# Windowed attention of two blocks: the first block's attention output token-major, turned by TensorE

## Chip, cores and metric

One core of one Trainium2 chip runs the whole program. The metric is the device time in microseconds of one execution. Three executions of the kernel before took 7315.06, 7320.16 and 7320.90 us; the median, 7320.16 us, is what the changed kernel is compared with.

## What is computed

A float32 image batch x of 32 x 56 x 56 x 96 goes through two transformer blocks with attention in windows. The first (called swin in the code) has 7 x 7 windows shifted by 3, 12 heads of 8 channels, cosine attention with a learned bias and a mask, and normalises after each residual branch. The second (plain) has 8 x 8 windows and 6 heads; the change doesn't touch it. Of the first block this matters here:

```python
attn = softmax(einsum('whqd,whkd->whqk', q, k) / clip(norms) / tau + bias + mask)
out = einsum('whqk,whkd->whqd', attn, v)          # 49 queries, 49 keys, 8 channels a head
out = out.transpose(0, 2, 1, 3).reshape(-1, 49, 96) @ proj_w + proj_b
x = shortcut + layernorm(out)                     # eps 1e-5
x = x + layernorm(gelu(x @ fc1_w + fc1_b) @ fc2_w + fc2_b)
```

## The kernel before, in words

`swin_block` goes over 256 groups of 8 windows (4 pairs of windows, 392 tokens). Each engine runs its own `body(g, phase)`, a fixed hand-written list of steps, once per group; a step names the group it works on relative to g, so `mix(-1, 0)` is pair 0 of the group before, and up to seven groups are under way at once. `run_groups` unrolls 56 bodies in a hardware loop. Nothing but the written order and semaphore waits decides when a step runs: an engine takes its steps strictly in the written order, and a step that waits holds up all that stand behind it.

The places that the change and the prediction speak of are these.

- **psP**, one PSUM bank. `turn_probs(d, p, part)` on PE (L479) turns three pairs of heads of the exponentials into it, and `copy_turned` on ACT (L622) copies them to `probT`. There are 8 such turns in a group, and each must wait until the copy of the turn ahead of it is done.
- **psO**, one PSUM bank, holds the attention output. `mix(d, p)` (L493) makes it feature-major: the values of two heads, spread over 32 columns, are the stationary operand, and the turned exponentials, 49 columns, move. One pair takes 12 matmuls in three bands of 32 output rows; a float32 matmul stands in the trace as two records, so 24 records. After pairs 1 and 3 come 6 more matmuls (L497) with `sum_heads`, which add up the exponentials of two pairs.
- ACT turns the sums into reciprocals with a logarithm and an exponential (`log_totals` L635, `invert_totals` L640), and DVE multiplies (`normalise`, L759) into `mixedT`, which `project` (L504) reads.
- **Dense bank C** (of three PSUM banks A, B, C in `psM`). `project(-2, C)` writes the projection of 4 pairs; ACT squares it (`square_y`, L687); DVE sums the squares (`sum_y`, L772) and then copies the projection with its gain (`read_y`, L766), which frees the bank. The next to write it is `hidden(-3, 0, C)` (L444), the first third of the MLP's first layer; it waits for `read_y`. After it `keys(2, C)` and `key_norms(2, C)` use the bank.
- POOL adds the epsilon (L891) and takes the power -1/2 (L897); DVE's `residual` (L782) then makes `x1` in four instructions, one to a pair.

## Time and profile before

| | us |
|---|---|
| median of 3 executions | 7320.16 |
| span of the profiled execution | 7322.4 |
| PE busy in the span | 7021.7 (96%) |
| DVE busy | 6310.8 (86%) |
| ACT busy | 6294.8 (86%) |
| POOL busy | 5480.1 (75%) |

For the profiled execution no time of its own is given beside its span; the span lies 2.2 us above the median of the three runs. About the first 4430 us are the first block. Busy time of PE is a weak sign by itself, since matmuls overlap and their ends are modelled: what a stretch of PE costs is better read as the distance from its first start to the first start of the next stretch, and so it is read throughout.

### The profile page before, as it was taken

What the parts mean: (1) busy time and instruction counts of PE and PEld (TensorE: products, weight loads), DVE (VectorE), ACT (ScalarE), POOL (GpSimd) and SP (SyncE); (2) the same over time, 40 slices, a digit from 0 to 9 for tenths busy, and PEclk for the clock granted to TensorE, in tenths of its full rate; (3) what the DMA queues carried; (4) which work ended last, traced back from release to release, by engine and by line L of the source; (5) the groups of instructions that cost most, each with busy time, mean ns of one, the idle gap of its engine ahead of it and who ended that gap; (6) DMA issues with size and microseconds to landing.
All of it is one profiled execution on the core that took longest, in us unless ns stands there. A gap on an engine that the chain in (4) does not pass through costs nothing. (4 is left out here: it accounts for less than half of the span.)

```text
span 7322.4 us, 312543 instructions
## 1 busy us (share of the span) xinstructions
PE 7021.7 (96%) x110894; PEld 5453.8 (74%) x110894; DVE 6310.8 (86%) x13114; ACT 6294.8 (86%) x11444; POOL 5480.1 (75%) x6349
## 2 busy tenths in 40 slices
PE   6999999999999999999999995999999999999998
PEld 4777777777777777777777774777777777777777
DVE  5888888888888888888888885888888888888886
ACT  5999999999998999999999995877887877877877
POOL 3777777777777777777777775777777777777776
PEclk9999999999999999999999997999999999999999
DMA  0111111111111111111111111111111111111111
GB/s 21 29 30 30 30 29 30 29 29 30 30 30 29 30 30 29 30 30 30 29 30 30 30 26 27 44 44 44 44 44 44 44 44 43 44 44 44 45 44 36
DMA packets 367610, 252.62 MB, mean 34 GB/s; under 512 B 271816, under 2 KB 347336, under 8 KB 366152
## 3 DMA queue, kind: packets, MB, share of 16 engines
q1 hardware_dynamic: 366154, 233.04, 12.4%
q8 instruction: 934, 15.30, 0.9%
q14 instruction: 522, 4.28, 0.2%
HBM read 78.64 MB, written 77.07 MB: 21 GB/s over the span
## 5 line engine op out<-in xcount | busy, mean ns | idle before, releaser
L879 POOL TENSOR_TENSOR swin_score<-swin_score,swin_top 113x588 f32<-113x588 f32 x1024 | 1203.1, 1175 | 744.2 <-DVE swin_top L751 743.5
L622 ACT ACTIVATE swin_probT<-swin_ps_probs 128x339 f32<-128x339 f32 x2048 | 922.0, 450 | 198.7 <-PE swin_ps_probs L479 177.4
L479 PE MATMUL swin_ps_probs<-swin_ident,swin_prob 113*128 113x113 f32 x6144 | 991.8, 270 | 6.7 <-ACT swin_probT L622 6.7
L1564 POOL TENSOR_TENSOR plain_prob<-plain_prob,plain_inv_total 128x384 f32<-128x384 f32 x784 | 634.4, 830 | 450.1 <-DVE plain_inv_total L1477 450.1
L479 PEld LDWEIGHTS swin_ps_probs<-swin_ident,swin_prob 113*128 113x128 f32 x6144 | 667.9, 141 | 355.1 <-issue 320.7
L746 DVE TENSOR_TENSOR swin_score<-swin_ps_scores,swin_bias_tab 113x588 f32<-113x588 f32 x1024 | 777.9, 760 | 175.1 <-PE swin_ps_scores L469 173.8
L751 DVE TENSOR_REDUCE swin_top<-swin_score 113x12 f32<-113x588 f32 x1024 | 769.0, 751 | 0.2
L628 ACT ACTIVATE swin_prob<-swin_score 113x588 f32<-113x588 f32 x1024 | 719.0, 702 | 5.8 <-POOL swin_score L879 2.9
L782 DVE SCALAR_TENSOR_TENSOR swin_x<-swin_y,swin_y_rstd,swin_x_res 98x96 f32<-98x96 f32 x1024 | 601.7, 645 | 0.8 <-POOL swin_y_rstd L897 0.7
L1289 PE MATMUL plain_ps_dense<-plain_w_fc,plain_hid 128*128 128x96 f32 x4704 | 589.1, 275 | 2.2 <-ACT plain_hid L1362 2.2
L493 PEld LDWEIGHTS swin_ps_mixed<-swin_probT,swin_v_heads 128*32 128x32 f32 x24576 | 422.3, 109 | 222.2 <-issue 145.7
L469 PE MATMUL swin_ps_scores<-swin_k_heads,swin_q_hat 32*64 32x196 f32 (+1 forms) x12288 | 577.8, 347 | 4.6 <-DVE swin_score L746 4.6
L562 PE MATMUL swin_ps_dense<-swin_w_fc,swin_hid 128*98 128x96 f32 x6144 | 577.5, 251 | 1.2 <-ACT swin_hid L699 1.2
L493 PE MATMUL swin_ps_mixed<-swin_probT,swin_v_heads 128*32 128x49 f32 x24576 | 562.8, 210 | 1.7 <-ACT swin_probT L622 1.0
L1289 PEld LDWEIGHTS plain_ps_dense<-plain_w_fc,plain_hid 128*128 128x128 f32 x4704 | 561.4, 193 | 3.2 <-ACT plain_hid L1362 3.0
L562 PEld LDWEIGHTS swin_ps_dense<-swin_w_fc,swin_hid 128*98 128x98 f32 x6144 | 559.6, 168 | 1.5 <-ACT swin_hid L699 1.5
L1362 ACT ACTIVATE plain_hid<-plain_ps_dense,plain_b_fc 128x512 f32<-128x512 f32 x588 | 404.1, 687 | 172.9 <-PE plain_ps_dense L1209 154.9
L1248 PE MATMUL plain_ps_probs<-plain_ident,plain_prob 128*128 128x128 f32 x2352 | 413.6, 285 | 107.5 <-ACT plain_probT L1350 88.8
L1248 PEld LDWEIGHTS plain_ps_probs<-plain_ident,plain_prob 128*128 128x128 f32 x2352 | 263.8, 142 | 327.1 <-issue 298.9
L885 POOL TENSOR_TENSOR swin_x_res<-swin_x_in,swin_res_row 98x384 f32<-98x384 f32 x256 | 256.2, 1001 | 291.2 <-DVE swin_x L782 235.6
L1443 DVE TENSOR_TENSOR plain_score<-plain_ps_scores,plain_top 128x384 f32<-128x384 f32 x784 | 437.2, 558 | 26.8
L1350 ACT ACTIVATE plain_probT<-plain_ps_probs 128x384 f32<-128x384 f32 x784 | 382.4, 488 | 79.3 <-PE plain_ps_probs L1248 71.5
(188 smaller groups left out, 20880.6 us busy)
## 6 DMA issues: line engine op xcount, KB each, us to landing
swin_k_heads<-swin_k_hat SPq DMA_DIRECT2D x1024, 36.8 KB
plain_x_in<-between_blocks SPq DMA_DIRECT2D x784, 48.0 KB, 2.2
plain_k_heads<-plain_k_hat SPq DMA_DIRECT2D x392, 96.0 KB, 2.1
out_dram<-plain_x SPq DMA_DIRECT2D x784, 48.0 KB
swin_x_in<-in_x SPq DMA_DIRECT2D x224, 136.5 KB
between_blocks<-swin_x SPq DMA_DIRECT2D x224, 136.5 KB
swin_x_in<-in_x SPq DMA_DIRECT2D x224, 19.5 KB
between_blocks<-swin_x SPq DMA_DIRECT2D x224, 19.5 KB
```

What stands on the lines that cost most here:

```text
L479: last = nc.tensor.transpose(psP[:, n * QT:(n + 1) * QT], prob[0:QT, p, 2 * hp:2 * hp + 2, :].rearrange('p h k -> p (h k)'), ident[0:QT, 0 ...
L493: last = nc.tensor.matmul(psO[32 * band:32 * band + 32, first:first + WIN], v_heads[:, (phase + d) % 4, 2 * p + half, band, n, :], probT[: ...
L562: last = nc.tensor.matmul(psM[0:TT, bank, p * DIM:(p + 1) * DIM], hid[:, c, p * TT:(p + 1) * TT], w_fc2[:, c, :], start=c == 0, stop=c == ...
L622: nc.scalar.activation(to, psP[:, 0:3 * QT], ACT.Copy).then_inc(did['probT'], 1)
L628: nc.scalar.activation(prob[0:QT, p, :, 0:WIN], score[0:QT, p % 2, :].rearrange('p (h k) -> p h k', k=WIN), ACT.Exp).then_inc(did['prob'], 1)
L746: nc.vector.tensor_tensor(score[0:QT, p % 2, :].rearrange('p (b n) -> p b n', b=BANDS), psS[0:QT, :, 0:BC], kind, ALU.add).then_inc(did['s ...
L751: nc.vector.tensor_reduce(top[0:QT, p % 2, :], score[0:QT, p % 2, :].rearrange('p (h k) -> p h k', k=WIN), AX.X, ALU.max).then_inc(did['to ...
L782: last = nc.vector.scalar_tensor_tensor(x1[:, p, :], y[:, p, :], y_rstd[:, p:p + 1], x_res[:, (phase + d) % 4, p, :], ALU.mult, ALU.add)
L879: nc.gpsimd.tensor_tensor(view, view, bcast(top[0:QT, p % 2, :], 2, WIN), ALU.subtract).then_inc(did['shifted'], 1)
L1248: last = nc.tensor.transpose(psP[:, hp * QT:(hp + 1) * QT], prob[0:QT, p, 2 * hp:2 * hp + 2, :].rearrange('p h k -> p (h k)'), ident[0:QT, ...
L1289: last = nc.tensor.matmul(psM[0:TT, bank, p * DIM:(p + 1) * DIM], hid[:, c, p * TT:(p + 1) * TT], w_fc2[:, c, :], start=c == 0, stop=c == ...
L1564: nc.gpsimd.tensor_tensor(pair, pair, bcast(inv_total[0:QT, p // 2, p % 2 * heads:(p % 2 + 1) * heads], 2, WIN), ALU.mult).then_inc(did['p ...
```

## The change

Only the first block changes.

- **mix** has its operands exchanged. The turned exponentials are now the stationary operand, 32 and 17 query columns at a time, and 18 columns of values move: 16 channels of a pair of heads and 2 columns of ones, which give the sums of the exponentials. A pair takes 24 matmuls (48 records) into four column places of 32 output rows; the sum matmuls are gone.
- **scale_mixed** on DVE (one per group) takes the reciprocal of 48 sums and scales the output into `mixed`, token-major. **turn_mixed** on PE, 4 matmuls with identity columns into psP, makes it feature-major, and **copy_mixed** on ACT copies it to `mixedT`. The logarithms, exponentials and `normalise` go.
- The epsilons stand in an extra column of the squares, so POOL's two additions go; the sums run over 97 columns instead of 96.
- The first residual is made in two passes: POOL's `scale_y` multiplies by the power, one instruction of 98 x 384, and DVE adds, one instruction of 98 x 384, instead of four on DVE.
- The order changes on all four engines.

PE, in the middle of a body, from the turn of pair 1, second part (L479 of before, L480 of after), to the turn of pair 2, second part. L504 and L507 are `project`, L548 and L551 turn x1, L562 and L565 are the MLP's output, L500 is `turn_mixed`. Before:

```order
L476 REGISTER_ALU
L479 MATMUL swin_ps_probs<-swin_ident,swin_prob 128x113 x3
L504 MATMUL swin_ps_dense<-swin_w_proj,swin_mixedT 98x96 x4
L455 REGISTER_ALU
L548 MATMUL swin_ps_dense<-swin_ident,swin_x1 96x98 x4
L476 REGISTER_ALU
L479 MATMUL swin_ps_probs<-swin_ident,swin_prob 128x113 x3
L562 MATMUL swin_ps_dense<-swin_w_fc2,swin_hid 98x96 x12
L476 REGISTER_ALU
L479 MATMUL swin_ps_probs<-swin_ident,swin_prob 128x113 x3
```

After:

```order
L475 REGISTER_ALU
L480 MATMUL swin_ps_probs<-swin_ident,swin_prob 128x113 x3
L454 REGISTER_ALU
L551 MATMUL swin_ps_dense<-swin_ident,swin_x1 96x98 x4
L498 REGISTER_ALU
L500 MATMUL swin_ps_probs<-swin_ident,swin_mixed 96x98 x4
L565 MATMUL swin_ps_dense<-swin_w_fc2,swin_hid 98x96 x12
L480 MATMUL swin_ps_probs<-swin_ident,swin_prob 128x113 x3
L507 MATMUL swin_ps_dense<-swin_w_proj,swin_mixedT 98x96 x4
L475 REGISTER_ALU
L480 MATMUL swin_ps_probs<-swin_ident,swin_prob 128x113 x3
```

`turn_mixed` has come in behind the turn of x1, and `project` has moved from ahead of the turn of x1 to behind the MLP's output and one more turn of the exponentials.

ACT, the same part of the body, from the logarithm of the norms (L676, L674) on. L687 and L685 are `square_y`, L622 and L626 `copy_turned`, L628 and L632 exponentials, L638 is `copy_mixed`. Before:

```order
L676 ACTIVATE swin_sq_norm<-swin_sq_norm 96x784
L693 ACTIVATE swin_x1T_high<-swin_ps_dense 96x392
L687 ACTIVATE swin_y_sq<-swin_ps_dense 98x384
L618 REGISTER_ALU
L622 ACTIVATE swin_probT<-swin_ps_probs 128x339
L681 ACTIVATE swin_sq_norm<-swin_sq_norm 96x784
L626 REGISTER_ALU
L628 ACTIVATE swin_prob<-swin_score 113x12x49
L618 REGISTER_ALU
L622 ACTIVATE swin_probT<-swin_ps_probs 128x339
```

After:

```order
L674 ACTIVATE swin_sq_norm<-swin_sq_norm 96x784
L691 ACTIVATE swin_x1T_high<-swin_ps_dense 96x392
L638 ACTIVATE swin_mixedT<-swin_ps_probs 96x14x4x7
L679 ACTIVATE swin_sq_norm<-swin_sq_norm 96x784
L630 REGISTER_ALU
L632 ACTIVATE swin_prob<-swin_score 113x12x49
L622 REGISTER_ALU
L626 ACTIVATE swin_probT<-swin_ps_probs 128x339
L630 ISA
L632 ACTIVATE swin_prob<-swin_score 113x12x49
L685 ACTIVATE swin_y_sq<-swin_ps_dense 98x4x96
```

`square_y` has moved behind a copy of turned exponentials and two exponentials, and `copy_mixed` stands where it stood.

DVE, from the low part of x1 (L841, L835) to the bias of the second pair's scores (L746, L741). L772 and L769 are `sum_y`, L766 and L763 `read_y`. Before:

```order
L841 TENSOR_TENSOR swin_x1T_low<-swin_ps_dense,swin_x1T_high 96x392
L772 TENSOR_REDUCE swin_y_var<-swin_y_sq 98x4
L766 TENSOR_TENSOR swin_y<-swin_ps_dense,swin_gain1 98x384
L824 REGISTER_ALU
L825 SCALAR_TENSOR_TENSOR swin_k_hat<-swin_qk,swin_inv_tau,swin_sq_norm 96x392
L791 TENSOR_TENSOR swin_z<-swin_ps_dense,swin_row_fc2 98x384
L744 REGISTER_ALU
L746 TENSOR_TENSOR swin_score<-swin_ps_scores,swin_bias_tab 113x588
```

After:

```order
L835 TENSOR_TENSOR swin_x1T_low<-swin_ps_dense,swin_x1T_high 96x392
L818 REGISTER_ALU
L819 SCALAR_TENSOR_TENSOR swin_k_hat<-swin_qk,swin_inv_tau,swin_sq_norm 96x392
L785 TENSOR_TENSOR swin_z<-swin_ps_dense,swin_row_fc2 98x384
L769 TENSOR_REDUCE swin_y_var<-swin_y_sq 98x4
L763 TENSOR_TENSOR swin_y<-swin_ps_dense,swin_gain1 98x384
L739 REGISTER_ALU
L741 TENSOR_TENSOR swin_score<-swin_ps_scores,swin_bias_tab 113x588
```

`sum_y` and `read_y` have moved behind the keys' scaling and the read of the MLP's output.

The diff, cut to its core and with 16 spaces of indent taken off:

```diff
+    V = 2 * D + 2
...
-        v_heads = sb('v_heads', [128, 4, WINDOWS, BANDS, HB, 32])
+        v_heads = sb('v_heads', [128, 4, WINDOWS, HP, V])
         score = sb('score', [128, 2, SC])
         top = sb('top', [128, 2, heads])
         prob = sb('prob', [128, PAIRS, heads, HALF])
         probT = sb('probT', [128, PAIRS, HP, QT])
-        inv_total = sb('inv_total', [DIM, 2 * TT])
...
+        inv_total = sb('inv_total', [128, PAIRS * HP, 2])
+        mixed = sb('mixed', [128, PAIRS, DIM])
...
+    nc.vector.memset(psO[32:HALF, 0:PAIRS * HP * V], 1.0)
+    for odd in range(2):
+        for buffer in range(4):
+            ones = v_heads[odd * HALF:odd * HALF + WIN, buffer, :, :, 2 * D + odd]
+            nc.vector.memset(ones.rearrange('r w n -> r (w n)'), 1.0)
...
+            if p == 2 and part == 0:
+                pe.wait_ge(did['mixedT'], upto(g + d - 1))
...
             pe.wait_ge(did['v_heads'], upto(g + d))
             pe.wait_ge(did['probT'], upto(g + d, 2 * p + 1, 2 * PAIRS))
-            if p % 2 == 0:
-                mg, ms = before(g + d, p, 2)
-                pe.wait_ge(did['mixedT'], upto(mg, ms // 2, 2))
-            for half in range(2):
-                first = p % 2 * TT + half * WIN
-                for n in range(HB):
-                    for band in range(BANDS):
-                        last = nc.tensor.matmul(psO[32 * band:32 * band + 32, first:first + WIN], v_heads[:, (phase + d) % 4, 2 * p + half, band, n, :], probT[:, p, band * HB + n, half * HALF:half * HALF + WIN], start=n == 0, stop=n == HB - 1)
-            if p % 2 == 1:
-                for n in range(HB):
-                    for band in range(BANDS):
-                        last = nc.tensor.matmul(psO[32 * band:32 * band + 32, SUMS:SUMS + 2 * TT], sum_heads[:, n, :], all_windows(probT[:, p - 1:p + 1, band * HB + n, 0:WIN]), start=n == 0, stop=n == HB - 1)
+            pe.wait_ge(did['mixed'], upto(g + d - 1))
+            for hp in range(HP):
+                for half in range(2):
+                    for a, b in ((0, 32), (32, WIN)):
+                        out = psO[half * HALF + a:half * HALF + b, (p * HP + hp) * V:(p * HP + hp + 1) * V]
+                        last = nc.tensor.matmul(out, probT[:, p, hp, half * HALF + a:half * HALF + b], v_heads[:, (phase + d) % 4, 2 * p + half, hp, :], start=True, stop=True)
             last.then_inc(did['mixed_made'], 1)
...
+    def turn_mixed(d):
+        if exists(g + d, groups):
+            pe.wait_ge(did['mixed'], upto(g + d))
+            pe.wait_ge(did['probT'], upto(g + d + 1, 3, 2 * PAIRS))
+            for p in range(PAIRS):
+                last = nc.tensor.matmul(psP[0:DIM, p * TT:(p + 1) * TT], mixed[0:QT, p, :], both_windows, start=True, stop=True)
+            last.then_inc(did['mixed_turned'], 1)
+
     def project(d, bank):
         if exists(g + d, groups):
-            pe.wait_ge(did['mixedT'], upto(g + d, 1, 2))
+            pe.wait_ge(did['mixedT'], upto(g + d))
...
     turn_probs(-1, 1, 1)
+    free(('xT', 2), ('q_read', 1), ('hid', -4, 1, CHUNKS), ('x1T_low', -4))
+    turn_x1(-3, A)
+    turn_mixed(-2)
+    free(('sq_norm', 1), ('v_heads', 1), ('hid', -4, 2, CHUNKS), ('fc2_read', -5))
+    output(-4, B)
+    turn_probs(-1, 2, 0)
     free(('sq_norm', 1), ('k_read', 1), ('hid', -4, 0, CHUNKS), ('proj_read', -3))
     project(-2, C)
-    free(('xT', 2), ('q_read', 1), ('hid', -4, 1, CHUNKS), ('x1T_low', -4))
-    turn_x1(-3, A)
-    turn_probs(-1, 2, 0)
-    free(('sq_norm', 1), ('v_heads', 1), ('hid', -4, 2, CHUNKS), ('fc2_read', -5))
-    output(-4, B)
     turn_probs(-1, 2, 1)
     mix(-1, 1)
     scores(0, 1)
...
-    def log_totals(d, h):
-        if exists(g + d, groups):
-            act.wait_ge(did['mixed_made'], upto(g + d, 2 * h + 1, PAIRS))
-            mg, ms = before(g + d, 2 * h + 1, 2)
-            act.wait_ge(did['mixedT'], upto(mg, ms // 2, 2))
-            nc.scalar.activation(inv_total[:, :], psO[0:DIM, SUMS:SUMS + 2 * TT], ACT.Ln).then_inc(did['log_total'], 1)
-
-    def invert_totals(d, h):
-        if exists(g + d, groups):
-            act.wait_ge(did['log_total'], upto(g + d, h, 2))
-            nc.scalar.activation(inv_total[:, :], inv_total[:, :], ACT.Exp, scale=-1.0).then_inc(did['inv_total'], 1)
+    def copy_mixed(d):
+        if exists(g + d, groups):
+            act.wait_ge(did['mixed_turned'], upto(g + d))
+            act.wait_ge(did['proj_made'], upto(g + d - 2))
+            nc.scalar.activation(in_tiles(mixedT[0:DIM, parity(d), :]), in_windows(psP[0:DIM, 0:NT]), ACT.Copy).then_inc(did['mixedT'], 1)
...
     copy_turned(-1, 1, 1)
     log_norms(1)
     high_x1(-3, A)
-    square_y(-2, C)
-    copy_turned(-1, 2, 0)
+    copy_mixed(-2)
     invert_norms(1)
     exponentials(-1, 3)
+    copy_turned(-1, 2, 0)
+    exponentials(0, 0)
+    square_y(-2, C)
     copy_turned(-1, 2, 1)
-    exponentials(0, 0)
-    log_totals(-1, 0)
-    invert_totals(-1, 0)
     copy_turned(-1, 3, 0)
...
-    log_totals(-1, 1)
     spread_values(2, B)
     copy_turned(0, 0, 1)
-    invert_totals(-1, 1)
...
-    def normalise(d, h):
-        if exists(g + d, groups):
-            dve.wait_ge(did['inv_total'], upto(g + d, h, 2))
-            dve.wait_ge(did['proj_made'], upto(g + d - 2))
-            quarters = slice(h * COLS // 2, (h + 1) * COLS // 2)
-            out = in_tiles(mixedT[0:DIM, parity(d), :])[:, quarters]
-            nc.vector.tensor_tensor(out, in_windows(psO[0:DIM, 0:2 * TT]), in_windows(inv_total[:, :]), ALU.mult).then_inc(did['mixedT'], 1)
+    def scale_mixed(d):
+        if exists(g + d, groups):
+            dve.wait_ge(did['mixed_made'], upto(g + d, PAIRS - 1, PAIRS))
+            dve.wait_ge(did['mixed_turned'], upto(g + d - 1))
+            made = psO[0:QT, 0:PAIRS * HP * V].rearrange('p (n c) -> p n c', c=V)
+            nc.vector.reciprocal(inv_total[0:QT, :, :], made[:, :, 2 * D:V]).then_inc(did['inv_total'], 1)
+            dve.wait_ge(did['inv_total'], upto(g + d))
+            out = mixed[0:QT, :, :].rearrange('p w (n o d) -> p (w n) o d', o=2, d=D)
+            nc.vector.tensor_tensor(out, made[:, :, 0:2 * D].rearrange('p n (o d) -> p n o d', d=D), bcast(inv_total[0:QT, :, :], 3, D), ALU.mult).then_inc(did['mixed'], 1)
...
     def residual(d):
         if exists(g + d, groups):
-            dve.wait_ge(did['y_rstd'], upto(g + d))
-            dve.wait_ge(did['proj_read'], upto(g + d))
+            dve.wait_ge(did['y_scaled'], upto(g + d))
             dve.wait_ge(did['x_res'], upto(g + d))
             dve.wait_ge(did['x1_turned'], upto(g + d - 1))
             dve.wait_ge(did['x1_res'], upto(g + d - 1))
-            for p in range(PAIRS):
-                last = nc.vector.scalar_tensor_tensor(x1[:, p, :], y[:, p, :], y_rstd[:, p:p + 1], x_res[:, (phase + d) % 4, p, :], ALU.mult, ALU.add)
-            last.then_inc(did['x1'], 1)
+            nc.vector.tensor_tensor(x1[:, :, :], y[:, :, :], x_res[:, (phase + d) % 4], ALU.add).then_inc(did['x1'], 1)
...
-    normalise(-2, 1)
     floor_norms(1)
     greatest(-1, 3)
     add_bias(0, 0)
     low_x(2)
     greatest(0, 0)
     low_x1(-3, A)
+    scale_k(1)
+    read_z(-4, B)
     sum_y(-2)
     read_y(-2, C)
-    scale_k(1)
-    read_z(-4, B)
     add_bias(0, 1)
-    normalise(-1, 0)
     greatest(0, 1)
     scale_q(1)
     sum_z(-4)
@@ -861,6 +853,7 @@
     read_q(2, A)
     greatest(0, 2)
     residual(-2)
+    scale_mixed(-1)
     add_bias(0, 3)
...
-    def epsilon_y(d):
+    def rstd_y(d):
         if exists(g + d, groups):
             pool.wait_ge(did['y_var'], upto(g + d))
-            pool.wait_ge(did['y_rstd'], upto(g + d - 1))
-            nc.gpsimd.tensor_tensor(y_eps[:, :], y_var[:, :], epsilon[:, :], ALU.add).then_inc(did['y_eps'], 1)
-
-    def rstd_y(d):
-        if exists(g + d, groups):
-            pool.wait_ge(did['y_eps'], upto(g + d))
-            pool.wait_ge(did['x1'], upto(g + d - 1))
-            nc.gpsimd.tensor_tensor(y_rstd[:, :], y_eps[:, :], half_power[:, :], ALU.pow).then_inc(did['y_rstd'], 1)
+            pool.wait_ge(did['y_scaled'], upto(g + d - 1))
+            nc.gpsimd.tensor_tensor(y_rstd[:, :], y_var[:, :], half_power[:, :], ALU.pow).then_inc(did['y_rstd'], 1)
+
+    def scale_y(d):
+        if exists(g + d, groups):
+            pool.wait_ge(did['proj_read'], upto(g + d))
+            pool.wait_ge(did['y_rstd'], upto(g + d))
+            nc.gpsimd.tensor_tensor(y[:, :, :], y[:, :, :], bcast(y_rstd[:, :], 2, DIM), ALU.mult).then_inc(did['y_scaled'], 1)
...
-    epsilon_z(-5)
     shift(0, 0)
     rstd_z(-5)
     norm_z(-5)
     residual_x1(-3)
     square_z(-4)
-    epsilon_y(-2)
+    rstd_y(-2)
     shift(0, 1)
-    rstd_y(-2)
+    scale_y(-2)
     gain_z(-4)
```

## Rows read from the trace of the kernel before

**Rows 1.** Windows view, 2000 to 3000 us: length, then busy us of PE, PEld, DVE, ACT, POOL.

```profile
2000.00:3000.00 1000.00, 996.92 (x16745) 756.38 (x16744) 887.70 (x1479) 930.81 (x1775) 770.66 (x827) 0.99 0.11 30
```

**Rows 2.** Timeline of PE, one group: start, length, line, out<-in, shapes, records.

```profile
2000.79 0.45 PE L479 MATMUL swin_ps_probs<-swin_ident,swin_prob 113*128 113x113 f32 x3
...
2001.66 0.55 PE L493 MATMUL swin_ps_mixed<-swin_probT,swin_v_heads 128*32 128x49 f32 x24
2002.14 0.51 PE L479 MATMUL swin_ps_probs<-swin_ident,swin_prob 113*128 113x113 f32 x3
2002.49 0.85 PE L504 MATMUL swin_ps_dense<-swin_w_proj,swin_mixedT 97*98 97x96 f32 x8
2003.18 0.50 PE L548 MATMUL swin_ps_dense<-swin_ident,swin_x 98*96 98x98 f32 x4
2003.52 0.46 PE L479 MATMUL swin_ps_probs<-swin_ident,swin_prob 113*128 113x113 f32 x3
2003.81 2.24 PE L562 MATMUL swin_ps_dense<-swin_w_fc,swin_hid 128*98 128x96 f32 x24
2005.89 0.46 PE L479 MATMUL swin_ps_probs<-swin_ident,swin_prob 113*128 113x113 f32 x3
2006.27 0.55 PE L493 MATMUL swin_ps_mixed<-swin_probT,swin_v_heads 128*32 128x49 f32 x24
...
2007.42 0.56 PE L469 MATMUL swin_ps_scores<-swin_k_heads,swin_q_hat 32*64 32x196 f32 x12
2007.91 0.51 PE L479 MATMUL swin_ps_probs<-swin_ident,swin_prob 113*128 113x113 f32 x3
2008.19 0.42 PE L444 MATMUL swin_ps_dense<-swin_x1T_high,swin_w_fc_high 96*128 96x392 f32 x1
...
2010.87 0.42 PE L444 MATMUL swin_ps_dense<-swin_xT_high,swin_w_qk_high 96*96 96x392 f32 x1
...
2014.20 0.94 PE L521 MATMUL swin_ps_dense<-swin_w_qkv,swin_xT 128*49 128x48 f32 x32
2015.07 0.56 PE L469 MATMUL swin_ps_scores<-swin_k_heads,swin_q_hat 32*64 32x196 f32 x12
...
2017.57 0.45 PE L479 MATMUL swin_ps_probs<-swin_ident,swin_prob 113*128 113x113 f32 x3
```

**Rows 3.** Timeline of PE in the second block, values of one group and what follows.

```profile
5006.88 1.14 PE L1268 MATMUL plain_ps_dense<-plain_w_qkv,plain_xT 128*64 128x48 f32 x32
5007.95 0.31 PE L1299 MATMUL plain_ps_turn<-plain_ident,plain_x_norm 128*96 128x128 f32 x1
```

**Rows 4.** Timeline of ACT, the same group of the first block.

```profile
2001.28 0.46 ACT L622 ACTIVATE swin_probT<-swin_ps_probs 128x339 f32<-128x339 f32 x1 [0.46 <-PE swin_ps_probs L479]
2001.63 0.69 ACT L628 ACTIVATE swin_prob<-swin_score 113x588 f32<-113x588 f32 x1
2002.22 0.47 ACT L653 ACTIVATE swin_xT_high<-swin_ps_dense 96x392 fp32r<-96x392 f32 x1
2002.69 0.45 ACT L622 ACTIVATE swin_probT<-swin_ps_probs 128x339 f32<-128x339 f32 x1
...
2004.16 0.48 ACT L687 ACTIVATE swin_y_sq<-swin_ps_dense 98x384 f32<-98x384 f32 x1
...
2010.23 1.07 ACT L699 ACTIVATE swin_hid<-swin_ps_dense,swin_b_fc 128x392 f32<-128x392 f32 x2
```

**Rows 5.** Timeline of DVE, the same group.

```profile
2005.43 0.54 DVE L772 TENSOR_REDUCE swin_y_var<-swin_y_sq 98x4 f32<-98x384 f32 x1
2005.89 0.54 DVE L766 TENSOR_TENSOR swin_y<-swin_ps_dense,swin_gain 98x384 f32<-98x384 f32 x1
...
2014.08 2.36 DVE L782 SCALAR_TENSOR_TENSOR swin_x<-swin_y,swin_y_rstd,swin_x_res 98x96 f32<-98x96 f32 x4
```

**Rows 6.** One line's view, the second block's reciprocal: ns minimum, median, maximum.

```profile
L1477 DVE RECIPROCAL plain_inv_total<-plain_total x392: 227/228/229, 4501.1 to 7280.1; 128x12 f32<-128x12 f32 x196
```

55 lines of the change are left out of this document (19 added, 36 removed).

## The prediction

> **What bounds the kernel now.** I read the busy time of a stretch first. In 1000 us of the first block PE is busy for 996.92 us, ACT for 930.81, DVE for 887.70 and POOL for 770.66, with PE's granted clock at 0.99, its upper level [rows 1]. Busy PE alone says little, so next comes the timeline of PE over one group, and what the reader is to see there is the distance from the first start of one stretch to that of the next [rows 2]. A turn of exponentials starts at 2000.79 and the same one again at 2017.57: a group takes 16.78 us, and 256 groups make 4296 of the span's 7322 us. No idle time stands in brackets in these rows: each stretch follows the one ahead of it at once. So PE sets the pace, and ACT, at 93%, is close behind. A change that only frees ACT, DVE or POOL gives nothing; what counts is the length of PE's stretches and any wait that PE gets.
>
> **Mix and sums.** Today the four pairs cost four stretches. Pair 0 runs from 2001.66 to 2002.14, 0.48 us; pair 1 with its sums from 2006.27 to 2007.42, 1.15 us [rows 2]. Pairs 2 and 3 repeat this, so 3.26 us a group. The new stretch isn't in the trace, and is priced by its loads. The values of the first block (49 columns loaded, 48 moving, two halves of the array side by side, 16 records each) take 2014.20 to 2015.07, 0.87 us [rows 2]; those of the second block, with 64 columns loaded and the same 48 moving, take 5006.88 to 5007.95, 1.07 us [rows 3]. The same moving columns and 15 more loaded ones cost 0.20 us over 16 records, so here the load sets the pace, at 0.83 ns a column. Switching to the next kind of work costs about 0.15 us: pair 0's eight rounds of three records that move 49 columns are 8 x 41 = 0.33 of their 0.48 us, if moving costs 0.83 ns a column too. Then a record of the values takes (0.87 - 0.15) / 16 = 45 ns, that is 49 x 0.83 and 4 more, and a record with 32 loaded columns 31 ns. Four column places work side by side; the places with 32 columns have 12 records each: 12 x 31 = 0.37 us, and 0.13 for the switch (the last record is shorter), 0.50 us a pair. Four pairs are 2.00, a gain of **1.26 us**. Bounds: were the 18 moving columns to set the pace (15 + 4 ns), a pair would take 0.36; were each of the 48 records to take what one of today's 24 takes, (0.48 - 0.13) / 24 = 14.6 ns, 0.83. I take 0.50, since the load's price comes from two rows.
>
> **turn_mixed** is 4 matmuls, 8 records of 96 loaded and 98 moving columns. `project` has 8 records of nearly that shape and takes 2002.49 to 2003.18: **+0.69 us** on PE.
>
> **The wait at psP.** turn_mixed writes the bank of the turned exponentials, and so waits for ACT's copy of the turn just ahead of it. Today `project` and the turn of x1 lie between that turn and the next; now only the turn of x1 does. From the start of the turn at 2000.79, ACT's copy of it, exponentials, the high part of x and the second copy (2001.28, 2001.63, 2002.22, 2002.69) run without a gap, and the second copy ends at 2002.69 + 0.45 = 2003.14, 2.35 us after that start [rows 4]. PE's own work up to turn_mixed is 0.87 (2000.79 to 2001.66), 0.50 for the mix, 0.35 for the turn and 0.34 for x1's turn: 2.06 [rows 2]. How long PE takes after a copy: the first GELU of two (1.07 us together from 2010.23, the first about 0.59) ends at 2010.82, and the keys, which need its bank, start at 2010.87 [rows 2, 4], so 0.05. And a stretch that starts out of a wait loses about 0.06, as the turn at 2002.14 (0.35 long) does against that at 2003.52 (0.29). So 2.35 + 0.01 + 0.05 + 0.06 - 2.06 = **+0.41 us**. Behind it on PE stand the MLP's output, the next turn and `project`.
>
> **The wait at dense bank C.** `project` now comes after the MLP's output and a turn, and its reader has moved on ACT and on DVE. Count from the start of that turn (today's 2003.52) to the end of `read_y`: the copy starts 0.49 later (2000.79 to 2001.28), square_y after one copy and one exponential, 0.35 and 0.59 (2001.28, 2001.63, 2002.22), takes 0.48; 0.05 to DVE; sum_y to read_y 0.46 (2005.43, 2005.89), read_y 0.54; 0.05 back to PE and 0.06 for the start: 3.07 us [rows 2, 4, 5]. PE in that time: turn 0.29, project 0.69, turn 0.38 (2005.89 to 2006.27), mix 0.50, scores 0.49 (2007.42 to 2007.91), turn 0.28: 2.63 us, and then stands before the hidden layer, which needs bank C. **+0.44 us.** Today the same bank is free 1.76 us ahead of its need: read_y ends at 2006.43, hidden starts at 2008.19. Every step behind it on PE comes later by this wait: the rest of the hidden layer, then scores, keys and queries.
>
> **What is given back.** Today the keys start 0.05 after the first GELU ends, that is, they wait for ACT; the turn ahead of them would let them go some 0.10 sooner. ACT reaches its GELU as before while PE gets there 0.44 later, so this wait is gone: **-0.10 us**.
>
> **Edits at nothing.** The next turn of exponentials now also waits for copy_mixed, but the MLP's output, 2.08 us (2003.81 to 2005.89 [rows 2]), lies between on PE, and ACT has only the high part of x1 and the copy to do. On DVE the bias of the second pair's scores is queued behind sum_y and read_y; its scores end 2.35 us after the turn that I count from, read_y at 3.0, so the bias comes 0.6 later at most, and the scores that need its bank come after the hidden layer. The mix of the next group waits for scale_mixed, which stands ahead of the last bias on DVE and so is done before that group's first scores. ACT loses four instructions a group and gains a copy; DVE loses two multiplications and 2.36 us of residual [rows 5] and gains an addition of 0.54 to 1.08 (once or twice the 0.54 of read_y, which has as many elements), a product of 0.54, and a reciprocal of 48 columns, 0.23 to 0.91 (once or four times the 0.23 that 12 columns take [rows 6]). At worst 0.17 more than the residual alone, ahead of the last bias of a group; PE's work hides it, and a group that grows by as much leaves the slack as it was. POOL exchanges two small additions for scale_y; its wait for DVE's maxima covers that, and its result is wanted only by the residual, some 2 us later. The extra column of the squares is one in 97.
>
> **The sum** is -1.26 + 0.69 + 0.41 + 0.44 - 0.10 = **+0.18 us a group**, 256 x 0.18 = 46 us: the profiled execution would have a span of 7322.4 + 46 = 7368 us. Its span is 2.2 above the median, so I forecast 7366 us, 0.6% slower.
>
> **Rivals.** (1) *The bank C wait doesn't come*, since read_y is done in time; then the sum is +0.18 - 0.44 + 0.10 = -0.16 us, 41 us less than today, 7279 us. For it speaks that ACT, relieved of its logarithms, might run ahead; against it, that square_y can't start before `project` is done, and that ACT has a copy and an exponential to do between. The point from which it decides is 2.63 us from the turn to the end of read_y; I count 3.07. (2) *The small records don't run four at a time* but cost 14.6 ns each, 0.83 us a pair: pair 0 adds 0.33, pair 1's 0.33 goes into the wait at bank C, pairs 2 and 3 add 0.66: +0.99 us, 254 us more than my forecast, 7620 us. For it speaks that no row has four column places at work; against it, that today three do, and that the values run two halves at the load's pace. The Trainium skill, "TensorEngine Tiling (Array Packing)", section Instruction Overhead, speaks against the change itself: a matmul has some 60 cycles of overhead, so that one free column costs as much as sixty, and a small dimension is not the one to tile; an estimate from that, 60 cycles at the upper clock of 2.4 GHz or 25 ns for each of the 48 records, is 1.33 us a pair and would put the kernel past 8000 us, but it doesn't fit the 14.6 ns that a record takes here already. (3) *Both waits are there but shorter*, by 0.2 us together, for instance because pairs go at 0.43: then the time is within 0.2% of today's.
>
> **How the numbers follow.** Three runs of the kernel before differ by 0.08%; about 0.2%, 15 us or 0.06 us a group, is what can be told from no change. Chances: the forecast (both waits, 20 to 125 us slower) 0.61; rival 2 0.13; rival 3 0.12; rival 1 0.14. Slower is then 0.61 + 0.13 = 0.74, same 0.12, faster 0.14. The range leaves out rival 2 and half of rival 1: 7285 to 7450, whose upper end is a pair at 0.60 (0.1 more at pairs 0, 2 and 3, 77 us).
>
> **What would show it.** In the changed trace: a stretch of L492 at 0.50 us for 48 records; turn_mixed (L500) starting about 2.47 us after the first part of pair 1's turn, with a gap ahead of it that ACT's copy ends; the first L445 of the hidden layer starting only when DVE's L763 ends, about 3.07 us after the turn ahead of `project`; no wait of the keys for the GELU. I am wrong if L492 takes far more or less than 0.50, or if the hidden layer follows its turn at once.

## The result and the profile after

The changed kernel takes 7413.4 us (median of four runs, 7409.8 to 7417.8) against 7320.5: a ratio of 1.0129, 95% interval 1.0115 to 1.0144. That is 93 us slower. The forecast had the direction and both waits, but 46 us: the loss is twice as large.

Windows view, 2000 to 3000 us, columns as in [rows 1]:

```profile
2000.00:3000.00 1000.00, 989.55 (x21004) 767.69 (x20993) 826.62 (x1276) 875.04 (x1564) 779.16 (x754) 1.00 0.11 30
```

PE had 16,745 records there and has 21,004; DVE and ACT are relieved by 6 to 7%, and PE is idle for 10 us where it had been idle for 3. Timeline of PE over one group, to be read as [rows 2]:

```profile
2129.25 0.50 PE L514 MATMUL swin_ps_dense<-swin_ident,swin_x_in 98*96 98x98 f32 x4
...
2130.25 0.46 PE L480 MATMUL swin_ps_probs<-swin_ident,swin_prob 113*128 113x113 f32 x3
2130.64 0.56 PE L468 MATMUL swin_ps_scores<-swin_k_heads,swin_q_hat 32*64 32x196 f32 x12
2131.13 0.59 PE L492 MATMUL swin_ps_mixed<-swin_v_heads,swin_probT 128*32 128x18 f32 x48
2131.65 0.51 PE L480 MATMUL swin_ps_probs<-swin_ident,swin_prob 113*128 113x113 f32 x3
2132.22 0.54 PE L551 MATMUL swin_ps_dense<-swin_ident,swin_x 98*96 98x98 f32 x4
2132.70 0.92 PE L500 MATMUL swin_ps_probs<-swin_ident,swin_mixed 113*96 113x98 f32 x8
2133.46 2.24 PE L565 MATMUL swin_ps_dense<-swin_w_fc,swin_hid 128*98 128x96 f32 x24
2135.54 0.45 PE L480 MATMUL swin_ps_probs<-swin_ident,swin_prob 113*128 113x113 f32 x3
2135.83 0.85 PE L507 MATMUL swin_ps_dense<-swin_w_proj,swin_mixedT 97*98 97x96 f32 x8
2136.54 0.51 PE L480 MATMUL swin_ps_probs<-swin_ident,swin_prob 113*128 113x113 f32 x3
2136.98 0.59 PE L492 MATMUL swin_ps_mixed<-swin_v_heads,swin_probT 128*32 128x18 f32 x48
2137.54 0.57 PE L468 MATMUL swin_ps_scores<-swin_k_heads,swin_q_hat 32*64 32x196 f32 x12
2138.04 0.51 PE L480 MATMUL swin_ps_probs<-swin_ident,swin_prob 113*128 113x113 f32 x3
2138.56 0.44 PE L445 MATMUL swin_ps_dense<-swin_x1T_high,swin_w_fc_high 96*128 96x392 f32 x1
...
2143.38 0.59 PE L492 MATMUL swin_ps_mixed<-swin_v_heads,swin_probT 128*32 128x18 f32 x48
2143.94 0.94 PE L524 MATMUL swin_ps_dense<-swin_w_qkv,swin_xT 128*49 128x48 f32 x32
2144.81 0.56 PE L468 MATMUL swin_ps_scores<-swin_k_heads,swin_q_hat 32*64 32x196 f32 x12
...
2146.31 0.50 PE L514 MATMUL swin_ps_dense<-swin_ident,swin_x_in 98*96 98x98 f32 x4
```

This group takes 17.06 us, 0.28 more than the 16.78 before. The short waits have no brackets, but the distances show them. The turn at 2131.65 takes 0.57 instead of 0.35: the turn of x1 behind it stands until ACT's high part of x (`high_x`), which frees bank A for it, is done. That turn of x1 takes 0.48 instead of 0.34: turn_mixed stands until ACT's copy of the turned exponentials is done, the wait at psP. The turn at 2138.04 takes 0.52 instead of 0.28: the wait at bank C. ACT, then DVE, of the same group:

```profile
2131.69 0.48 ACT L651 ACTIVATE swin_xT_high<-swin_ps_dense 96x392 fp32r<-96x392 f32 x1
2132.20 0.46 ACT L626 ACTIVATE swin_probT<-swin_ps_probs 128x339 f32<-128x339 f32 x1
```

```profile
2137.96 0.55 DVE L763 TENSOR_TENSOR swin_y<-swin_ps_dense,swin_gain 98x384 f32<-98x384 f32 x1
```

They end at 2132.17, 2132.66 and 2138.51; the turn of x1, turn_mixed and hidden start 0.04 to 0.05 later. The mixes take 0.52, 0.56 and 0.56, not 0.50. The waits of PE's loads from 300 to 4400 us, by who ended them (us in total, times, longest), name two of these releasers in the second and third line. Those of the first line are of turns, such as the one at 2138.04, whose loads stand idle without a stretch growing longer, and the wait of turn_mixed is mostly too short for this view:

```profile
PEld swin_ps_probs L480 <- ACT swin_probT L626: 89.4, 368, 0.3
PEld swin_ps_dense L551 <- ACT swin_xT_high L651: 62.3, 233, 0.4
PEld swin_ps_dense L445 <- DVE swin_y L763: 45.2, 212, 0.2
```

But 0.28 x 256 is 72 us, not 93. The rest is in other groups. I took the distance between the first starts of successive PE stretches in 240 groups (300 to 4,400 us) and call the sum of their medians a **typical group**. It is 16.775 us before and 17.047 after, +0.272 or 70 us. Six groups in each trace lie at a loop's end and are some 3 to 4 us longer: 0.084 and 0.091 us if spread over all groups, 2 us more. What the remaining groups have above the typical one, the **late part**, is 0.004 us a group before and 0.082 after, 20 us. These three make the 91 us by which the span grew. In 38 groups it is over 0.15 us, in none before. Timeline of PE in such a group:

```profile
1970.63 0.59 PE L492 MATMUL swin_ps_mixed<-swin_v_heads,swin_probT 128*32 128x18 f32 x48
1971.20 0.81 PE L524 MATMUL swin_ps_dense<-swin_w_qkv,swin_xT 128*49 128x48 f32 x26
1972.47 0.38 PE L524 MATMUL swin_ps_dense<-swin_w_qkv,swin_xT 128*49 128x48 f32 x6 [0.46 <-issue]
```

The values stop after 26 of their 32 records, where the program has no wait, and the loads stop with them. So the program waits for no data there. Instructions come by DMA too, in packets of 16 KB; the view of DMA from 300 to 4400 us gives for that queue, kernel before, then after (packets, MB, share):

```profile
q8 instruction: 578, 9.47, 1.0%
```

```profile
q8 instruction: 716, 11.73, 1.2%
```

These are TensorE's instructions. In each of the fourteen kernels of this document one packet of that queue goes with 253 to 254 instructions of TensorE (matmuls, loads and those of its sequencer, 300 to 4400 us; 146,621 before, 181,726 after), while ACT, for one, has from 20 to 28 to a packet. And the interruptions follow the packets. Inside the mixes and the values of the kernel after, 19 records start more than 0.2 us after the one ahead of them, and all 19 start 1.24 to 1.59 us after such a packet has landed; of the other records in these stretches 2% start 1.2 to 1.6 us after one. The kernel before has no such interruption. Records that come more than 0.1 us later than is usual at their place add up to 0.093 us a group in the kernel after, 0.065 of it at records that start 1.15 to 1.7 us after a packet; before it is 0.013 and 0.002. So most of the late part is late instructions; the runs below change their number and their places.

### The profile page after: what moved, and what is told of

Same layout as the page of the kernel before. It is cut to its first block and busy times, and to the rows that moved or that the text cites. A ratio compares the mean times of both kernels' runs of the same rounds, so it can differ in the third digit from the quotient of the medians.

```text
span 7413.7 us, 349869 instructions
## 1 busy us (share of the span) xinstructions
PE 7084.3 (96%) x131374; PEld 5575.3 (75%) x131374; DVE 6119.4 (83%) x12355; ACT 6135.9 (83%) x10676; POOL 5583.6 (75%) x6093
## 5 line engine op out<-in xcount | busy, mean ns | idle before, releaser
L872 POOL TENSOR_TENSOR swin_score<-swin_score,swin_top 113x588 f32<-113x588 f32 x1024 | 1276.2, 1246 | 964.2 <-DVE swin_top L746 961.5
L626 ACT ACTIVATE swin_probT<-swin_ps_probs 128x339 f32<-128x339 f32 x2048 | 925.0, 452 | 487.3 <-PE swin_ps_probs L480 472.6
L480 PE MATMUL swin_ps_probs<-swin_ident,swin_prob 113*128 113x113 f32 x6144 | 1004.6, 272 | 9.5 <-ACT swin_probT L626 7.5
L480 PEld LDWEIGHTS swin_ps_probs<-swin_ident,swin_prob 113*128 113x128 f32 x6144 | 662.6, 141 | 356.7 <-issue 233.5
L741 DVE TENSOR_TENSOR swin_score<-swin_ps_scores,swin_bias_tab 113x588 f32<-113x588 f32 x1024 | 779.5, 761 | 40.2 <-PE swin_ps_scores L468 14.3
L746 DVE TENSOR_REDUCE swin_top<-swin_score 113x12 f32<-113x588 f32 x1024 | 772.7, 755 | 9.1
L632 ACT ACTIVATE swin_prob<-swin_score 113x588 f32<-113x588 f32 x1024 | 716.8, 700 | 5.5 <-POOL swin_score L872 2.6
L492 PEld LDWEIGHTS swin_ps_mixed<-swin_v_heads,swin_probT 128*17 128x17 f32 (+1 forms) x49152 | 503.8, 103 | 221.2 <-issue 148.0
L492 PE MATMUL swin_ps_mixed<-swin_v_heads,swin_probT 128*32 128x18 f32 (+1 forms) x49152 | 605.6, 184 | 0.7 <-ACT swin_probT L626 0.4
L565 PE MATMUL swin_ps_dense<-swin_w_fc,swin_hid 128*98 128x96 f32 x6144 | 576.6, 251 | 1.1 <-ACT swin_hid L697 1.1
L565 PEld LDWEIGHTS swin_ps_dense<-swin_w_fc,swin_hid 128*98 128x98 f32 x6144 | 555.9, 168 | 1.4 <-ACT swin_hid L697 1.4
L813 DVE TENSOR_SCALAR swin_sq_norm<-swin_ps_dense 96x784 f32<-96x784 f32 x256 | 248.6, 971 | 274.5 <-issue 208.6
L1427 DVE TENSOR_REDUCE plain_top<-plain_ps_scores 128x6 f32<-128x384 f32 x784 | 422.8, 539 | 28.1 <-PE plain_ps_scores L1213 27.9
```

The costliest lines, as they stand in the source:

```text
L480: last = nc.tensor.transpose(psP[:, n * QT:(n + 1) * QT], prob[0:QT, p, 2 * hp:2 * hp + 2, :].rearrange('p h k -> p (h k)'), ident[0:QT, 0 ...
L492: last = nc.tensor.matmul(out, probT[:, p, hp, half * HALF + a:half * HALF + b], v_heads[:, (phase + d) % 4, 2 * p + half, hp, :], start=T ...
L565: last = nc.tensor.matmul(psM[0:TT, bank, p * DIM:(p + 1) * DIM], hid[:, c, p * TT:(p + 1) * TT], w_fc2[:, c, :], start=c == 0, stop=c == ...
L626: nc.scalar.activation(to, psP[:, 0:3 * QT], ACT.Copy).then_inc(did['probT'], 1)
L632: nc.scalar.activation(prob[0:QT, p, :, 0:WIN], score[0:QT, p % 2, :].rearrange('p (h k) -> p h k', k=WIN), ACT.Exp).then_inc(did['prob'], 1)
L741: nc.vector.tensor_tensor(score[0:QT, p % 2, :].rearrange('p (b n) -> p b n', b=BANDS), psS[0:QT, :, 0:BC], kind, ALU.add).then_inc(did['s ...
```

## The experiments

All times are medians of runs beside runs of the kernel before (7315 to 7317 us there, 7320.5 beside the kernel after); a ratio is to that kernel. turn(3,0) is the turn of pair 3, first part, and mix2 the mix of pair 2; turn(0,0) and turn(0,1) belong to the next group. The diffs are cut to what moves, with ... where lines are left out.

| run | time, us | ratio, interval | typical group | late part a group |
|---|---|---|---|---|
| before | 7320.5 | 1 | 16.775 | 0.004 |
| after | 7413.4 | 1.0129 (1.0115 to 1.0144) | 17.047 | 0.082 |
| norm_part | 7313.0 | 0.9995 (0.9985 to 1.0004) | 16.791 | -0.007 |
| mix_32_rows | 7390.7 | 1.0099 (1.0082 to 1.0116) | 16.999 | 0.008 |
| wide_mix | 7471.5 | 1.0210 (1.0193 to 1.0227) | 17.293 | 0.012 |
| mix2_early | 7525.9 | 1.0281 (1.0264 to 1.0298) | 17.466 | 0.073 |
| both_filled | 7414.7 | 1.0131 (1.0114 to 1.0148) | 17.021 | 0.069 |
| read_first | 7413.9 | 1.0139 (1.0122 to 1.0156) | 16.926 | 0.196 |
| out_first | 7299.0 | 0.9978 (0.9968 to 0.9987) | 16.606 | 0.090 |
| out_read | 7278.0 | 0.9951 (0.9935 to 0.9968) | 16.474 | 0.125 |
| mix_order | 7279.1 | 0.9946 (0.9929 to 0.9962) | 16.475 | 0.129 |
| out_read_apart | 7292.8 | 0.9969 (0.9958 to 0.9981) | 16.642 | 0.018 |
| mix2_keys | 7254.4 | 0.9914 (0.9897 to 0.9930) | 16.476 | 0.030 |
| act_order | 7229.1 | 0.9882 (0.9865 to 0.9898) | 16.342 | 0.077 |

**One part alone: norm_part.** The kernel before, with epsilons in the squares and the residual in two passes:

```diff
-nc.gpsimd.tensor_tensor(y_eps[:, :], y_var[:, :], epsilon[:, :], ALU.add)
+nc.gpsimd.tensor_tensor(y[:, :, :], y[:, :, :], bcast(y_rstd[:, :], 2, DIM), ALU.mult)
...
-nc.vector.scalar_tensor_tensor(x1[:, p, :], y[:, p, :], y_rstd[:, p:p + 1], x_res[:, (phase + d) % 4, p, :], ALU.mult, ALU.add)
+nc.vector.tensor_tensor(x1[:, :, :], y[:, :, :], x_res[:, (phase + d) % 4], ALU.add)
```

> The kernel before with one part of the change alone: epsilons in an extra column of the squares, the residual in two passes (GpSimd scales y, VectorE adds); attention as before. The prediction put this part at nothing: GpSimd and VectorE have idle time, x1 is not waited for. So 7315 +- 15 us. Rival: the later x1 makes turn_x1 wait or VectorE's 0.6 us less per group speeds up the softmax; neither engine is waited for by TensorE in a typical group of the kernel before, so more than 15 us either way would show a wait at turn_x1 (slower) or fewer waits (faster).

7313.0 us, no difference that can be measured. So what the change costs is in the attention part and its order.

**The wait at psP: out_first.**

```diff
+                    output(-4, B, range(1))
...
                     turn_x1(-3, A)
                     turn_mixed(-2)
...
-                    output(-4, B)
+                    output(-4, B, range(1, PAIRS))
```

> The changed kernel with one edit: the first quarter of the MLP's output (6 of its 24 matmuls, 0.52 us) stands ahead of turn_x1 and turn_mixed instead of behind them, so that TensorE has work while ScalarE copies pair 1's turned exponentials out of psP. In the changed kernel the stretch from turn(1,1) to turn_mixed is 0.37 us longer than TensorE's own work (turn 0.57 instead of 0.35, turn_x1 0.49 instead of 0.34). Theory A (the waits that TensorE shows set the period): both stretches fall back to 0.35 and 0.34, a group takes 16.68 instead of 17.05 us, 256 groups save 95 us: about 7320 us. Theory B (the period is held by a chain through the other engines, TensorE only shows it there): the 0.37 us turn up again at another wait and the time stays at 7410 +- 15 us.

7299.0 us: 114 us less than after, and just faster than before. PE, where the waits were:

```profile
2128.63 0.51 PE L480 MATMUL swin_ps_probs<-swin_ident,swin_prob 113*128 113x113 f32 x3
2128.97 0.68 PE L565 MATMUL swin_ps_dense<-swin_w_fc,swin_hid 128*98 128x96 f32 x6
2129.49 0.50 PE L551 MATMUL swin_ps_dense<-swin_ident,swin_x 98*96 98x98 f32 x4
2129.83 0.85 PE L500 MATMUL swin_ps_probs<-swin_ident,swin_mixed 113*96 113x98 f32 x8
2130.51 1.72 PE L565 MATMUL swin_ps_dense<-swin_w_fc,swin_hid 128*98 128x96 f32 x18
```

The turn is back at 0.34 and x1's at 0.34, and turn_mixed falls from 0.76 to 0.68: its start out of a wait had cost 0.07. The quarter fills both waits because it stands ahead of the turn of x1, which waited first. The typical group loses 0.44 us. Theory A holds here, and the 0.37 expected was short by turn_mixed's own part.

**The wait at bank C, first try: mix2_early and both_filled.**

```diff
                     turn_probs(-1, 3, 0)
+                    mix(-1, 2)
...
                     hidden(-3, 0, C)
...
                     keys(2, C)
-                    mix(-1, 2)
```

> The changed kernel with one edit: mix(-1, 2) stands ahead of the first hidden matmul instead of behind keys. It fills the wait for dense bank C (the stretch of turn(3,0) ahead of hidden is 0.52 us, TensorE's own is 0.28), and it is no longer in the dense run mix2, queries, turn, mix3, values, in which TensorE starts some 330 instructions in 3 us. Theory A (waits): -0.23 us per group, 59 us less, 7355 us. Theory F (part of the loss is TensorE's instructions arriving late in that dense run, 0.09 us per group on average, in values, the scores behind it and mix2): up to another 22 us go, 7335 us, and values is 0.87 us in all groups. Theory B (chain through other engines): 7410 +- 15 us.

> Both edits together: a quarter of the MLP's output ahead of turn_x1 and turn_mixed, and mix(-1, 2) ahead of the first hidden matmul. Theory A: -0.37 and -0.23 us per group add up, 154 us less, 7260 us; with theory F 7240 us. Theory B: well above, since ScalarE or VectorE then sets the pace; at most half of the sum, 7340 us or more.

7525.9 us, 112 us slower than after; with the first edit added 7414.7, 116 us slower than that edit alone. Theory A falls here, and no theory had the rise. The wait ahead of hidden is filled (turn(3,0) takes 0.44, which is a turn ahead of a mix), but key_norms waits 0.32 us, and the reason is on ACT. Timeline of PE and of ACT in mix2_early, then of ACT at the same place in the kernel after:

```profile
2128.70 0.51 PE L480 MATMUL swin_ps_probs<-swin_ident,swin_prob 113*128 113x113 f32 x3
2129.53 0.87 PE L540 MATMUL swin_ps_dense<-swin_qk_sq,swin_same_head 96*96 96x392 f32 x2 [0.32 <-ACT swin_qk_sq L669]
```

```profile
1999.90 1.07 ACT L697 ACTIVATE swin_hid<-swin_ps_dense,swin_b_fc 128x392 f32<-128x392 f32 x2
2001.38 0.45 ACT L626 ACTIVATE swin_probT<-swin_ps_probs 128x339 f32<-128x339 f32 x1 [0.42 <-PE swin_ps_probs L480]
2001.73 0.58 ACT L697 ACTIVATE swin_hid<-swin_ps_dense,swin_b_fc 128x392 f32<-128x392 f32 x1
2002.33 1.28 ACT L719 ACT_TABLE_LOAD   x1
2003.62 0.70 ACT L632 ACTIVATE swin_prob<-swin_score 113x588 f32<-113x588 f32 x1
2004.23 0.43 ACT L626 ACTIVATE swin_probT<-swin_ps_probs 128x339 f32<-128x339 f32 x1
2004.56 0.84 ACT L669 ACTIVATE swin_qk_sq<-swin_qk 96x784 f32<-96x784 f32 x1
```

```profile
2140.35 1.06 ACT L697 ACTIVATE swin_hid<-swin_ps_dense,swin_b_fc 128x392 f32<-128x392 f32 x2
2141.41 0.45 ACT L626 ACTIVATE swin_probT<-swin_ps_probs 128x339 f32<-128x339 f32 x1
```

Between its second and third GELU ACT copies the turn that PE makes behind hidden. In the kernel after it does so at once. With mix2 ahead of hidden that turn comes late, ACT stands for 0.42 us, and all that follows it on ACT (GELU, table load, exponentials, copy, squares) is late for turn(0,1) and key_norms on PE. From turn(3,0) to key_norms ACT's chain is as long as PE's own work; that was hidden before.

The late part doesn't fall either (0.073, and 0.069 with both edits), though theory F had 22 us for it. The values are hardly late any more (in 3 groups), but mix2 now starts 1.5 us behind mix1, as close as mix3 stands to mix2 in the kernel after, and the longest interruptions are in mix2. (The 330 instructions of the expectation are 268 in the trace: 134 records with their loads.)

**The wait at bank C, second try: read_first and out_read.** In the kernel after, then on top of out_first:

```diff
-                    sum_y(-2)
                     read_y(-2, C)
+                    sum_y(-2)
```

> The changed kernel with VectorE's read_y ahead of sum_y instead of behind it (two lines exchanged). Both wait for ScalarE's square_y; hidden waits for read_y, which frees dense bank C, and sum_y takes 0.48 us ahead of it. Theory A (the wait for bank C is paid in full): read_y ends 0.48 us earlier, TensorE arrives before that wait is due, the stretch of turn(3,0) falls from 0.52 to 0.28 us, 0.2 us per group: 7360 us (7350 to 7375). Theory G (from turn(3,0) on ScalarE's chain of copy, table load, three GELUs, table load, exponentials, copy and squares up to key_norms sets the pace, as in the run with mix2 moved, where the time rose by 112 us): key_norms waits instead, about 7410 us. sum_y comes 0.5 us later, and the y chain behind it on GpSimd has to have that slack; if not, turn_x1 waits for x1 and the time rises.

> A quarter of the MLP's output ahead of turn_x1 and turn_mixed (7299 us by itself), and read_y ahead of sum_y. Theory A: the two waits are independent, 0.2 us per group less than 7299: 7248 us (7240 to 7260). Theory G: 7299 us, the wait of turn(3,0) turns up at key_norms. Delays in values and its neighbours stay at about 0.09 us per group, since the instructions and their order on TensorE are those of the run with the output's quarter moved.

Alone nothing (7413.9); on top of out_first 21 us less, 7278.0, where 51 had been expected. The stretch of turn(3,0) is 0.28 in both: the wait is gone. But turn(3,1) takes 0.40 instead of 0.28, since the keys again wait for the first GELU, as in the kernel before. Alone it has a second taker: in 78 of the 240 groups the scores behind turn(1,0) start late, most of them by 0.2 to 0.3 us, for DVE's bias, which ends DVE's list; a likely way there is that sum_y and all that hangs on it up to the residual come 0.5 us later. In nearly all of these groups turn_mixed is 0.2 us later as well. Together this is 0.14 of its late part of 0.196 us. Waits of PE, then of its loads, in read_first, 1000 to 3000 us; in out_read neither line is among the longest:

```profile
PE swin_ps_scores L468 <- DVE swin_score L741: 5.4, 29, 0.2
```

```profile
PEld swin_ps_scores L468 <- DVE swin_score L741: 12.8, 34, 0.4
```

**Whose delay is the late part: mix_32_rows, out_read_apart.**

```diff
-                    nc.vector.memset(psO[32:HALF, 0:PAIRS * HP * V], 1.0)
+                    nc.vector.memset(psO[:, 0:PAIRS * HP * V], 1.0)
...
-                                    for a, b in ((0, 32), (32, WIN)):
+                                    for a, b in ((0, 32),):
```

> The changed kernel without the second matmul of each window (the 17 tokens from 32 on): 24 matmuls in a mix instead of 48, in two of the four column places. Its attention output for those tokens is left out. Theory L (the loads of one column place bound a mix: 12 loads of 32 columns): a mix keeps 0.50 us or more; mix2 and mix3 lose at most 0.065 us each, 33 us in all, and with the late instructions gone (theory F) 22 us more: 7355 to 7390 us. Theory R (matmuls are started one after the other at 11 to 12 ns each, whatever the place): a mix falls to about 0.40 us, mix2 and mix3 lose 0.17 us each, 85 us in all, with theory F 107: 7305 to 7330 us. mix0 and mix1 stand ahead of waits, so what they lose comes back as a longer wait under both.

7390.7 us, at the upper end of what theory L had (7355 to 7390). A mix takes 0.49 us in every place, a little under theory L's 0.50 and far from theory R's 0.40: with 24 matmuls the loads of a place set its length, and a fixed time for each matmul does not. The late part falls from 0.082 to 0.008 us, and the values take 0.87 in all groups, although their own data didn't change. The typical group loses only 0.05 us of mix2's and mix3's 0.15, since turn(0,1) and key_norms now wait for 0.05 each: ACT's chain again. On top of out_read, with all instructions kept and two of them moved:

```diff
                     turn_probs(0, 0, 0)
-                    mix(-1, 3)
...
                     values(2, B)
                     scores(0, 3)
                     turn_probs(0, 0, 1)
+                    mix(-1, 3)
...
-                    scale_mixed(-1)
                     add_bias(0, 3)
+                    scale_mixed(-1)
```

> The same, and mix(-1, 3) behind turn(0,1) instead of ahead of values, with VectorE's scale_mixed behind add_bias(0, 3): mix2 and mix3, each with 96 instructions in 0.56 us, then no longer lie within 2 us of each other. Theory F (TensorE's instructions arrive late in the dense run mix2, queries, turn, mix3, values): the delays of values and mix2 fall from 0.09 us per group to under 0.04, some 13 to 20 us less than the run without this edit, if nothing waits for mix3: scale_mixed ends 1 us later, ahead of its use at turn_mixed. If the delays come from the data of values (bank B, xT) and not from the instructions, they stay.

The late part falls from 0.125 to 0.018 us (27 us in 256 groups), as theory F has it; values are never late. The run is slower all the same, 7292.8: without mix3 ahead of it PE comes to scores(0,3) and turn(0,1) too early for ACT, and these and key_norms take 0.05, 0.09 and 0.07 longer.

**What a mix costs: wide_mix, mix_order.**

```diff
-                                    for a, b in ((0, 32), (32, WIN)):
+                                    for a, b in ((0, WIN),):
```

> The changed kernel with one matmul per window and two heads in a mix (49 tokens, two places of 64 columns) instead of two (32 and 17 tokens): 24 matmuls in a mix instead of 48, everything computed. Theory L (loads of one column place bound a mix, 0.83 ns a column and some 5 ns a load, as in values, whose 32 loads of 49 columns in two places take 0.87 us): 12 x 0.046 + 0.13 = 0.68 us a mix, mix2 and mix3 0.115 us longer each than 0.565; mix0 and mix1 lie ahead of waits of 0.37 and 0.23 us that hide theirs. Theory F (late instructions): the delays of 0.09 us per group are gone with 192 instructions less per group. Together +0.23 - 0.09 us per group: 7450 us (7435 to 7465); without F 7472 us. If the number of matmuls were what a mix costs, a mix would fall to about 0.45 us, and the time to 7340 us.

7471.5 us, outside the range expected and at the figure for no theory F; but the late part is gone (0.012 us), and mix0, which adds 0.14 us a group, is enough for what lies above the range. The first three mixes take 0.66 us, mix3 0.57 (behind it the values go on with the same number of loaded columns, which may be why). I was wrong that the wait at psP would hide mix0: the turn that ACT copies comes after it, so the wait starts later too, and turn_mixed is 0.14 us later. 12 loads of 49 instead of 32 columns make 0.66 - 0.49 = 0.17, or 0.83 ns a column, the price of [rows 2, 3].

```diff
-                                for half in range(2):
-                                    for a, b in ((0, 32), (32, WIN)):
+                                for a, b in ((0, 32), (32, WIN)):
+                                    for half in range(2):
```

> The kernel with a quarter of the output ahead and read_y ahead of sum_y (7278 us), with the order of a mix's matmuls changed: for each two heads first the 32 tokens of both windows, then the 17 of both, instead of 32, 17, 32, 17. A mix of 24 matmuls of 32 tokens takes 0.490 us; the 24 of 17 tokens, in two other column places, make it 0.520 to 0.565. If the order in which they are issued keeps the long places waiting, this order changes it: 0.50 to 0.53 for mix1 to mix3, up to 0.05 us each, 7245 to 7270 us. If the added matmuls cost by their number, nothing changes: 7278 +- 8 us.

7279.1, no difference, and each mix as long as before: the order isn't it.

**The best version: mix2_keys, act_order.** On top of out_read, then on top of that:

```diff
+                    mix(-1, 2)
...
                     keys(2, C)
-                    mix(-1, 2)
```

> The kernel with a quarter of the output ahead and read_y ahead of sum_y (7278 us), with mix(-1, 2) ahead of keys instead of behind it. There keys waits for the first GELU (dense bank C): the stretch of turn(3,1) is 0.40 us instead of 0.28. Theory A: mix2 fills that wait, 0.12 us per group, 7247 us. Theory G (ScalarE's chain from turn(3,0) over three GELUs to copy_turned(0,0,0) and the squares sets the pace from there to turn(0,1) and key_norms): the 0.12 us come back at turn(0,1) or key_norms, 7278 +- 8 us.

```diff
-                    exponentials(0, 1)
                     copy_turned(0, 0, 0)
                     square_qk(2)
+                    exponentials(0, 1)
```

> The kernel with mix2 ahead of keys (7254 us), with ScalarE's exponentials(0, 1) moved behind copy_turned(0, 0, 0) and square_qk(2), so that these two come 0.7 us earlier after the second table load. There turn(0,1) waits for that copy and key_norms for those squares: the stretches are 0.44 and 0.71 us instead of 0.35 and 0.66. Theory G (ScalarE's chain set the pace there): both waits go, 0.135 us per group, 7220 us (7210 to 7235); a group is then TensorE's own 16.34 us. If something else held turn(0,1) and key_norms, 7254 +- 8 us. Against it: exponentials(0, 1) ends 1.27 us later, 0.4 us ahead of add_bias(0, 3), which waits for it on VectorE; if that margin does not hold, the softmax of pair 3 comes late and the time rises.

With mix2 ahead of keys the typical group stays at 16.476 us: theory G, the wait moves from turn(3,1) to turn(0,1) and key_norms. The run is 24 us faster nevertheless, since mix2 and mix3 now start 2.1 us apart instead of 1.5 and the late part falls from 0.125 to 0.030 us, a second sign for theory F. Putting ACT's copy and squares ahead then takes those waits away, and the typical group falls by 0.134 us to 16.342, as theory G has it. The late part comes back in part (0.077), so the time is 7229.1 and not 7220. That is mostly something else than late instructions: records that are over 0.1 us late within 1.15 to 1.7 us of a packet make 0.019 us a group, as in mix2_keys, and where the rest comes from is open. Timeline of PE in that run; turn(0,1) takes 0.34, key_norms 0.67:

```profile
2127.87 0.51 PE L480 MATMUL swin_ps_probs<-swin_ident,swin_prob 113*128 113x113 f32 x3
2128.21 0.82 PE L540 MATMUL swin_ps_dense<-swin_qk_sq,swin_same_head 96*96 96x392 f32 x2
2128.88 0.50 PE L514 MATMUL swin_ps_dense<-swin_ident,swin_x_in 98*96 98x98 f32 x4
```

This version is 1.2% faster than the kernel before.

## Why the prediction was right and wrong

**The bound** was right: PE's stretches and waits set the time; norm_part, which changes DVE and POOL alone, moved nothing.

**The two waits** were there, and the distances nearly right: from pair 1's first turn to turn_mixed it is 2.45 us (forecast 2.47), from the turn ahead of project to hidden 3.02 (3.07). At psP the releaser was right at the end, but PE stands twice: 0.22 us ahead of the turn of x1, which the forecast passed over, for ACT's high part of x, and 0.15 ahead of turn_mixed for the copy. The distance doesn't change by that, since high_x stands ahead of the copy in ACT's chain. That chain wasn't quite gapless, either: the copy starts 0.03 after high_x ends, since it waits for the turn behind mix0. And the 0.06 of a start out of a wait was read from a turn, at 2002.14, that doesn't start out of one; it is 0.35 long in out_first too, where nothing waits. That out_first then showed 0.07 for turn_mixed is luck. At bank C, PE's own work fills more of the distance than I had counted, 2.78 us and not 2.63, so the wait itself is 0.24 and not 0.44. Rival 1, no wait at bank C, fell. The keys' wait for the GELU went, as foreseen, and came back as soon as the bank C wait was taken away.

**The mixes** are the term that was mis-sized. Four cost 0.52 + 0.56 + 0.56 + 0.57 = 2.21 us, not 2.00. mix2 and mix3 count in full, +0.13. mix1 only eats into the wait at bank C: the distance to hidden is 3.02 to 3.03 whether mix1 takes 0.49, 0.56 or 0.66. mix0 counts too, since the copy that turn_mixed waits for comes after it: with mix0 0.03 shorter (mix_32_rows) turn_mixed starts 0.03 earlier, with 0.14 longer (wide_mix) 0.14 later. Its 0.02 is inside the 2.45. The step that failed is that a place's 12 loads at 31 ns and one switch are all: this gives the 0.49 us of a mix of 24 matmuls to 0.01, but 24 more matmuls of 17 columns, in places that would otherwise be empty, aren't free. They add 0.03 to 0.075 us a mix, and the order doesn't matter. What stands behind a mix does: with 48 matmuls it takes 0.52 us ahead of a turn, of hidden (mix2_early) and of key_norms (out_read_apart), and 0.56 to 0.57 ahead of scores, keys, queries and values; with 24 it takes 0.49 ahead of any. Why, isn't settled; that PE can start them no faster wasn't tried, and would not by itself give this difference. It is far from rival 2: 0.565 us for 48 is 11.8 ns each at most, less than the 14.6 of a record before. The 25 ns estimated from the Trainium skill, "TensorEngine Tiling (Array Packing)", section Instruction Overhead, does not hold here.

**turn_mixed** takes 0.76 and not 0.69 when it starts out of the wait, +0.07; I had put the 0.06 of such a start with the wait, whose end was 0.02 early. With -0.05 at bank C and -0.04 in other stretches that open a little sooner, the typical group has +0.27 and not +0.18: 0.13 + 0.07 - 0.02 - 0.05 - 0.04 = 0.09, 23 us.

**The late part** wasn't in the sum at all: 20 us. This is the other step that failed, a term that the prediction put at nothing without naming it. I counted the added matmuls as time on the array, not as instructions that have to be brought. Each is two, a load and a matmul: a mix has 96 and had 48, or 72 with the sums, and PE runs through mix2, queries, a turn, mix3 and values, 268 instructions, in 3.0 us. Removing instructions (mix_32_rows, wide_mix) or spreading the same ones (out_read_apart, mix2_keys) takes most or all of the late part away; another order within a mix, or another dense place for mix2 (mix2_early), does not. With the interruptions that follow TensorE's packets this shows that instructions come too late for PE; what makes a packet late isn't shown. The Trainium skill, "Advanced Engine Details and Errata", section ISA Cache, says that an engine's instructions are held in cache lines of 16 KB, 256 instructions, 32 KB in all and 128 KB on TensorE. The trace agrees with the size of a line: 80 more records a group are 160 instructions, by that page an estimated 0.63 packets, and the queue brings 2.38 packets a group before and 3.01 after, 0.63 more. How many lines TensorE holds no run here shows.

The two gaps, 23 and 20 us, and 2 us at the loops' ends make the 45 us between forecast and result (47 by the medians).

**The edits at nothing** were that in the kernel after. But the slack beside them was thinner than I had it: ACT's chain from turn(3,0) to key_norms was just covered, and the edits that shortened PE's part of it (read_first, out_read, mix_32_rows, out_read_apart) showed the next wait.

## What to carry to other kernels

A wait on a saturated engine can be filled with work that lies behind it, but look first whether a link of another engine's chain lies between the old place and the new one: a quarter of the output cost nothing there and gave 114 us, mix2 at the next wait cost 112. Count the instructions of a stretch, not only its time: where many small matmuls follow each other, late instructions show as gaps inside a stretch in some groups and not in others, so compare the mean of the groups with a typical one. When a change takes load off one engine and puts waits on another, try the order before the change is given up: the same attention that cost 1.3% gave 1.2% after four small changes of order.

## What the runs showed of the hardware that was not expected

Four column places at work cost 11.8 ns a matmul at most (48 in 0.565 us), two of them 0.49 us for 24, and the two extra places are not free. TensorE stood for up to 1.7 us with no wait in the program, in the middle of a mix, in the run mix2_early; one of 1.4 us, 1.5 us after an instruction packet had landed:

```profile
2120.45 0.59 PE L492 MATMUL swin_ps_mixed<-swin_v_heads,swin_probT 128*32 128x18 f32 x47
2122.41 0.18 PE L492 MATMUL swin_ps_mixed<-swin_v_heads,swin_probT 128*17 128x18 f32 x1 [1.37 <-issue]
```

A reciprocal of 48 columns on DVE took 0.45 us, between one and four times the 0.23 of 12 columns [rows 6].
